# Each segment sum of the scan's loop issued twice into its bank

## Chip, cores and metric

One Trainium2 chip, all 8 of its cores. Cores 0 to 3 are one die, 4 to 7 the other. Each core runs the same program on its own inputs: two cores share one of the four sequences and divide it by halves from the attention on. The metric is the device time in microseconds of the slowest core.

## Reference, cut to what matters

Two layers over x of shape (4, 512, 512): a gated conditioning and a state-space block, a conditioning and a ternary feed-forward, a conditioning and attention, a conditioning and a second feed-forward. The change lies in the state-space block's scan, with 8 chunks of 64 tokens, 64 heads of 16 channels and a state of 128:

```
dA = dt * A;  dAc = cumsum(dA) within a chunk
seg  = dAc[..., l] - dAc[..., s]
Lmat = where(l >= s, exp(seg), 0)
y_diag = einsum('bclhn,bcshn,bclsh,bcshp->bclhp', C, B, Lmat, x * dt)
prev   = the chunks' states, carried from chunk to chunk with exp(dAc[last])
y_off  = einsum('bclhn,bclh,bchpn->bclhp', C, exp(dAc), prev)
y = y_diag + y_off + x * D
y = y * silu(z);  y = y * rsqrt(mean(y * y) + 1e-5) * norm_w;  out = y @ out_proj.T
```

## The kernel before

The program is a Bass program with one instruction stream for each engine, written out by hand, with semaphores between them. Activations lie with channels on the 128 partitions and the 512 tokens along the row. The state-space block (`mamba_phase`) projects, convolves, computes the chunks' states, and then runs the scan's loop over `HT` = 8 blocks `m` of 128 channels (8 heads each). A block has `TT` = 4 pieces `t` of 128 tokens (2 chunks), so 32 pieces `n = 4 m + t`.

For each piece there is:

- on TensorE a segment sum (`seg(n)`, L671): one matmul with 112 rows of bf16 that gives `seg` with its mask for 8 heads, 128 x 512 numbers, into one of three PSUM banks (`SEG_BANK` = 0, 2, 3). It is issued three pieces ahead, and waits for ScalarE to have read the bank (`act_exp`).
- on ScalarE its exponential into `m_late` (L898), one of four rooms.
- on VectorE the product with C times B (L1146, a masked tile).
- on TensorE the batch of piece `t` (L742): 16 small matmuls, 32 instructions in the profile, into `m_diag`.

For each block there is besides: the part of the carried states (`block_states`, L695: 7 matmuls of 64 columns, 14 instructions), the transposes of the next block's x (`block_x`, L683: 4), the decay's matmul (`block_decay`, L702), its exponential (L904), the scaled x (L1121, two halves, `by_dt`), and on VectorE the block sum (`block_sum`: L1131 and L1137, which ends with `dv_y`). GpSimd gates the block (L970, L973).

TensorE's order within block m is: batch 0, sum n+3; batch 1, sum, `block_states(m)`, `block_x(m+1)`; batch 2, sum; batch 3, sum; `block_decay(m+1)`. Block 0 has no `block_states` within the loop, as it is issued ahead of it behind the sums 0 to 2. The last block issues only one sum, and behind its batch 2 the first 3 of 8 input blocks of the output projection (L712). Batch 0 waits for the block sum before it (`dv_y`).

VectorE and GpSimd also do pieces of a later conditioning (`third`: clamps L209 and L210, scans L220, edges L234, the quotient L247) between the pieces of the loop, by the written lists `DVE_PIECES`, `ACT_PIECES` and `POOL_PIECES`; ScalarE adds sums of the feed-forward's weights (L1230). Behind the loop TensorE runs the output projection (L712) and the sums of squares (L707), and then the feed-forward follows.

"The convolution's tap on three engines" is a trait of this kernel's earlier part: two of the four taps are made by ScalarE, one of these is added by GpSimd, and two are made by VectorE.

Of the kernel before, what the change touches and what calls it, by code (L numbers as in the profile page):

```python
# [26 lines left out]
P = 128  # L27
# [362 lines left out]
def mamba_phase(nc, a, k):  # L390
# [6 lines left out]
    with ExitStack() as c:  # L397
        def sb(n, shape, dt=F32):
            return c.enter_context(nc.sbuf_tensor("m_" + n, shape, dt))

        def sem(n):
            return c.enter_context(nc.semaphore("m_" + n))
# [13 lines left out]
        seg_l = sb("seg_l", [P, HT, S], BF16)  # L416
        seg_r = sb("seg_r", [P, HT, HPT * CHUNK], BF16)
# [35 lines left out]
        bank = [c.enter_context(nc.psum_tensor(f"m_bank{i}", [P, 512], F32)) for i in range(5)]  # L453
# [14 lines left out]
        pe_in, pe_bt, pe_dt, pe_xt1, pe_cb, pe_cd, pe_st, pe_xt2, pe_yo, pe_ex, pe_seg, pe_yd, pe_ssq, pe_out = (  # L468
            sem("pe_" + n) for n in "in bt dt xt1 cb cd st xt2 yo ex seg yd ssq out".split())
# [18 lines left out]
        SEG_BANK, ROOMS = (0, 2, 3), 4  # L488

        SEG_ROWS, NPARTS, NMASK = 112, 24, 64  # L490
# [72 lines left out]
        def _(pe):  # L563
# [4 lines left out]
            def in_proj(first, width, out, tiles=range(CT)):  # L568
                for i in tiles:
                    mm = nc.tensor.matmul(out[0:width, :], win[:, i, first:first + width], cin[:, i, :],  # L570
                                          start=(i == 0), stop=(i == CT - 1))
                return mm
# [24 lines left out]
            for j in range(CT):  # L597
                pe.wait_ge(cond.ready, j + 1)
                for n in range(WAVE):
                    mm = in_proj(firsts[order[n]], width(order[n]), bank[n], (j,))  # L600
# [18 lines left out]
            for t in range(TT):  # L619
                mm = nc.tensor.transpose(bank[2][:, t * P:(t + 1) * P], xc[:, 8, t * P:(t + 1) * P], k.ident[:, :])  # L620
# [4 lines left out]
            for t in range(TT):  # L625
                for q in range(2):
                    s0 = (2 * t + q) * CHUNK
                    mm = nc.tensor.matmul(cbs[64 * q:64 * q + 64, t * CHUNK:(t + 1) * CHUNK],
                                          xc[:, 8, s0:s0 + CHUNK], xc[:, 9, s0:s0 + CHUNK], start=True, stop=True)
# [4 lines left out]
            for t in range(TT):  # L634
                mm = nc.tensor.transpose(bank[3][:, t * P:(t + 1) * P], dtd[:, t * P:(t + 1) * P], k.ident[:, :])
# [18 lines left out]
            for n in range(NCH - 1):  # L654
                t, q = n // 2, n % 2
                for h in range(2):
                    if n >= 2:
# [4 lines left out]
                                     start=True, stop=True).then_inc(pe_st, 1)  # L662

            def seg(n):


                m, t = n // TT, n % TT
                if n >= len(SEG_BANK):

                    pe.wait_ge(act_exp, n - len(SEG_BANK) + 1)  # L670
                nc.tensor.matmul(bank[SEG_BANK[n % len(SEG_BANK)]][:, :], seg_l[0:SEG_ROWS, m, t * P:(t + 1) * P], seg_r[0:SEG_ROWS, m, :],  # L671
                                 start=True, stop=True).then_inc(pe_seg, 1)

            def block_x(m):

# [42 lines left out]
            pe.wait_ge(scr, 16 + 6 * 16)  # L718
            pe.wait_ge(act_zc, HT)
            seg(0)  # L720
            block_x(0)

            pe.wait_ge(dv_st, 14)
            seg(1)
            seg(2)
            block_states(0)
            block_decay(0)
            for m in range(HT):
# [5 lines left out]
                for t in range(TT):  # L734
                    n = m * TT + t
# [3 lines left out]
                    for par in range(2):  # L739
                        for hp in range(4):  # L740
                            for q in range(2):
                                mm = nc.tensor.matmul(  # L742
                                    diag[32 * hp:32 * hp + 32, q, t * CHUNK:(t + 1) * CHUNK],
                                    xeo[64 * q:64 * q + 64, m % 2, par, t, 32 * hp:32 * hp + 32],
                                    lmat[64 * q:64 * q + 64, n % ROOMS, 2 * hp + par, :], start=(par == 0), stop=(par == 1))
# [1470 lines left out]
```

## Time and profile before

| | |
|---|---|
| median of 3 runs | 559.45 us (558.19 to 559.76) |
| the profiled execution's own time | 561.77 us |
| its span, slowest core (3) | 560.0 us |
| cores 0 to 3 | 556.9 to 560.0 us |
| cores 4 to 7 | 548.1 to 550.6 us |
| TensorE busy, core 3 | 441.3 us (79%) |
| VectorE busy | 392.9 us (70%) |
| ScalarE busy | 257.1 us (46%) |
| GpSimd busy | 224.9 us (40%) |

The granted clock is TensorE's share of its full speed of 2.4 GHz: 0.50 is 1.2 GHz. Busy time of TensorE is modelled at the ends of matmuls, so the distance from one start to the next tells more than a single duration. A wait is the idle time of an engine ahead of an instruction, put down to what ended it.

### The profile page before, as it was taken

To read this page: it belongs to the slowest core of one execution; us is meant where nothing else is said; L and a number is where in the kernel's file an instruction comes from. 1 tells how busy PE (TensorE), PEld (TensorE's weight loads), DVE (VectorE), ACT (ScalarE), POOL (GpSimd) and SP (SyncE) were. 2 spreads that over 40 slices of the span, in tenths; PEclk is the share of its full clock that TensorE was granted. 3 is DMA by queue.
4 is the path that set the end of the run, shared out by engine and by line. 5 is a ranking of instruction groups with operands and counts; after the bars stand their busy time and mean duration, and the time that the engine had idled before them with its cause. 6 is when DMAs were issued, how large, how long until landed. Compare 5 with 4: busy or idle time off the path is not lost. (4 is left out here: it accounts for less than half of the span.)

```text
span 560.0 us, 7251 instructions; the slowest of 8 cores (548.1 to 560.0 us)
## 1 busy us (share of the span) xinstructions
PE 441.3 (79%) x2630; PEld 245.4 (44%) x2630; DVE 392.9 (70%) x639; ACT 257.1 (46%) x442; POOL 224.9 (40%) x214
## 2 busy tenths in 40 slices
PE   0269998779788888997374748799996789999977
PEld 0023433244456556342221423344784355565655
DVE  5997799746697898488789998303406786668643
ACT  4424623660545566373779946211113434544521
POOL 5773645627354576635042341001214643333300
PEclk9997998959755555887567667678997889999999
DMA  7990002000940000800760000096033100000001
GB/s 205 322 235 10 2 15 28 0 0 1 278 156 2 22 2 2 298 2 0 225 225 0 3 0 1 7 325 195 1 76 97 54 0 2 1 1 1 2 1 37
DMA packets 11944, 39.67 MB, mean 71 GB/s; under 512 B 4164, under 2 KB 6596, under 8 KB 10244
## 3 DMA queue, kind: packets, MB, share of 16 engines
q1 hardware_dynamic: 11620, 33.96, 20.8%
q10 hardware_dynamic: 288, 5.24, 2.7%
q8 instruction: 21, 0.34, 0.2%
q14 instruction: 15, 0.12, 0.1%
HBM read 35.33 MB, written 0.72 MB: 64 GB/s over the span
## 5 line engine op out<-in xcount | busy, mean ns | idle before, releaser
L570 PE MATMUL m_bank<-cin,big 128*128 128x512 f32 (+1 forms) x88 | 45.4, 661 | 24.3 <-DVE cin L247 24.3
L1912 POOL TENSOR_SCALAR work<-work,a_total 128x128 f32<-128x128 f32 (+3 forms) x64 | 36.0, 565 | 64.1 <-DVE a_total L1961 64.1
L1877 ACT ACTIVATE work<-a_bank,a_nmax 128x128 f32<-128x128 f32 (+3 forms) x64 | 33.7, 527 | 56.7 <-DVE a_nmax L1956 56.1
L1956 DVE TENSOR_REDUCE a_nmax<-a_bank 128x1 f32<-128x128 f32 (+3 forms) x64 | 30.9, 484 | 19.3 <-PE a_bank L1773 19.1
L898 ACT ACTIVATE m_late<-m_bank 128x512 f32<-128x512 f32 x32 | 18.9, 594 | 52.0 <-PE m_bank L671 52.0
L220 DVE TENSOR_TENSOR_SCAN work<-dve_bank,edges,work 128x512 f32<-128x512 f32 x32 | 39.8, 1273 | 0.6
L570 PEld LDWEIGHTS m_bank<-cin,big 128*128 128x128 f32 (+1 forms) x88 | 17.1, 204 | 51.0 <-issue 44.0
L220 DVE TENSOR_TENSOR_SCAN work<-dve_bank,work 128x512 f32<-128x512 f32 x32 | 37.7, 1206 | 0.9 <-POOL work L165 0.9
L1771 PE MATMUL a_bank<-a_keys,a_q 64*128 64x128 f32 (+3 forms) x128 | 28.1, 518 | 10.4 <-ACT work L1877 10.3
L1368 PE MATMUL f_bank<-big,f_xq 128*128 128x512 bf16 x64 | 23.2, 536 | 14.7 <-ACT f_h L1452 11.5
L570 PE MATMUL m_diag<-cin,big 128*128 128x512 f32 x64 | 31.1, 626 | 4.0 <-ACT m_y L833 4.0
L1815 PE MATMUL a_bank<-a_q,big 128*128 128x256 f32 x128 | 33.4, 388 | 0.2 <-ACT a_q L1865 0.2
L1901 POOL TENSOR_TENSOR work<-work,a_rope 128x512 f32<-128x512 f32 x8 | 12.7, 1616 | 50.7 <-DMA work<-work 27.7
L742 PE MATMUL m_diag<-m_late,m_xeo 64*32 64x64 f32 x1024 | 21.6, 307 | 11.6 <-DVE m_late L1146 6.0
L1786 PE MATMUL a_bank<-ident,work 128*128 128x128 f32 x160 | 27.9, 283 | 2.7 <-DVE work L1970 2.7
L1970 DVE COPY work<-a_bank 128x128 f32<-128x128 f32 (+3 forms) x48 | 22.9, 477 | 7.9 <-PE a_bank L1786 7.8
L1749 PE MATMUL a_bank<-big,wq 128*128 128x256 f32 x128 | 28.2, 382 | 0.0
L1749 PEld LDWEIGHTS a_bank<-big,wq 128*128 128x128 f32 x128 | 24.6, 192 | 4.0 <-issue 0.6
L742 PEld LDWEIGHTS m_diag<-m_late,m_xeo 64*32 64x32 f32 x1024 | 14.3, 153 | 25.1 <-issue 25.0
L1392 PE MATMUL f_bank<-big,f_hq 128*128 128x512 bf16 x64 | 21.4, 508 | 4.8 <-ACT work L1475 4.8
L695 PEld LDWEIGHTS m_bank<-m_xc,work 128*128 128x128 f32 x112 | 24.8, 323 | 0.8 <-issue 0.2
L695 PE MATMUL m_bank<-m_xc,work 128*128 128x64 f32 x112 | 24.2, 407 | 0.0
(309 smaller groups left out, 1061.8 us busy)
## 6 DMA issues: line engine op xcount, KB each, us to landing
big<-in_w1T SPq DMA_DIRECT2D x1, 4096.0 KB, 19.5
work<-in_w2T SPq DMA_DIRECT2D x2, 2048.0 KB, 9.4
wq<-in_wq SPq DMA_DIRECT2D x1, 4096.0 KB, 20.5
big<-in_wo ACTq DMA_DIRECT2D x1, 4096.0 KB, 22.5
big<-in_winT SPq DMA_DIRECT2D x1, 2688.0 KB, 17.5
big<-in_winT SPq DMA_DIRECT2D x1, 2048.0 KB, 19.9
m_wout<-in_woutT SPq DMA_DIRECT2D x1, 2048.0 KB
m_y<-in_fT SPq DMA_DIRECT2D x4, 256.0 KB, 4.5
```

Of the source, the lines that this page charges most:

```text
L220: nc.vector.tensor_tensor_scan(self.pair[:, x, q, way], decay, self.pair[:, x, q, way], begin, ALU.mult, ALU.add).then_inc(self.scanned, 1)
L570: mm = nc.tensor.matmul(out[0:width, :], win[:, i, first:first + width], cin[:, i, :], start=(i == 0), stop=(i == CT - 1))
L695: mm = nc.tensor.matmul(bank[STATE_BANK][:, n * CHUNK:(n + 1) * CHUNK], prev[:, n - 1, m * P:(m + 1) * P], xc[:, 9, n * CHUNK:(n + 1) * CH ...
L742: mm = nc.tensor.matmul(diag[32 * hp:32 * hp + 32, q, t * CHUNK:(t + 1) * CHUNK], xeo[64 * q:64 * q + 64, m % 2, par, t, 32 * hp:32 * hp + ...
L1368: mm = nc.tensor.matmul(m1_ps[n % 3][:, :], xq[:, t, i, :], w1q[:, i, o * 512:(o + 1) * 512], start=(i == 0), stop=(i == CT - 1))
L1749: mm = nc.tensor.matmul(out[:, h * OWN:(h + 1) * OWN], wq[:, i, m * P:(m + 1) * P], cin_own[:, i, :], start=(i == 0), stop=(i == CT - 1))
L1771: nc.tensor.matmul(bank[(n + par) % 3][:, 0:w], q[rows, i, t * P:(t + 1) * P], keys[rows, i // 2, 0:w], start=True, stop=False)
L1786: mm = nc.tensor.transpose(bank[3 + n % 2][:, j * P:(j + 1) * P], probs[:, n % NP_, j * P:(j + 1) * P], k.ident[:, :])
L1815: mm = nc.tensor.matmul(to, wo[:, 2 * i + h, o * P:(o + 1) * P], heads[:, :, h, :], start=False, stop=(i == QD - 1 and h == 1 and o % 2 == 1))
L1877: nc.scalar.activation(probs[:, n % NP_, 0:w], bank[n % 3][:, 0:w], ACT.Exp, bias=nmax[:, n % 8:n % 8 + 1], accum_out=total[:, n % 8:n % 8 ...
L1912: nc.gpsimd.tensor_scalar(probs[:, n % NP_, 0:w], probs[:, n % NP_, 0:w], total[:, n % 8:n % 8 + 1], 1.0, ALU.mult, ALU.mult).then_inc(poo ...
L1956: nc.vector.tensor_reduce(nmax[:, n % 8:n % 8 + 1], bank[n % 3][:, 0:w], AX.X, ALU.max, negate=True).then_inc(dv_max, 1)
```

## The change

In `seg(n)` the same matmul, with the same operands and the same bank, is issued twice, one behind the other, each with `start=True`, so the second writes over what the first has written. The semaphore `pe_seg` is raised by the second alone. The result is the same. Everything else stays.

```diff
-                nc.tensor.matmul(bank[SEG_BANK[n % len(SEG_BANK)]][:, :], seg_l[0:SEG_ROWS, m, t * P:(t + 1) * P], seg_r[0:SEG_ROWS, m, :],
-                                 start=True, stop=True).then_inc(pe_seg, 1)
+                for again in range(2):
+                    mm = nc.tensor.matmul(bank[SEG_BANK[n % len(SEG_BANK)]][:, :], seg_l[0:SEG_ROWS, m, t * P:(t + 1) * P], seg_r[0:SEG_ROWS, m, :],
+                                          start=True, stop=True)
+                mm.then_inc(pe_seg, 1)
```

## Rows read from the trace of the kernel before

**Rows 1.** Spans and mean granted clock of the cores and dies.
```profile
core 3: 560.0 us, clock 0.809
...
die 0 (median of its cores): 558.9 us, clock 0.813
die 1 (median of its cores): 549.0 us, clock 0.852
```

**Rows 2.** Busy time by stage: stretch, length, engines, PEclk, DMA; core 3, then 4.
```profile
160.00:220.00 60.00, 51.44 (x896) 34.09 (x896) 50.92 (x70) 35.68 (x60) 34.06 (x27) 0.50 0.04 11
...
229.50:262.00 32.50, 32.50 (x68) 13.85 (x67) 25.36 (x24) 17.46 (x15) 21.36 (x9) 0.85 0.24 86
...
160.00:220.00 60.00, 50.28 (x868) 34.40 (x869) 51.52 (x70) 37.29 (x61) 34.78 (x27) 0.56 0.04 11
...
227.00:255.00 28.00, 27.90 (x67) 12.25 (x67) 22.64 (x22) 16.18 (x14) 18.70 (x8) 1.00 0.27 99
```

**Rows 3.** Waits of the loop, 140 to 232 us, core 3: total, times, longest.
```profile
ACT m_late L898 <- PE m_bank L671: 52.0, 21, 19.3
...
DVE m_xeo L1121 <- PE m_bank L683: 8.2, 7, 2.8
PE m_diag L742 <- DVE m_late L1146: 6.0, 7, 1.3
PE m_diag L742 <- DVE m_yt L1137: 5.6, 4, 2.6
```

**Rows 4.** The changed line's instructions: ns min/median/max, first and last start.
```profile
L671 PEld LDWEIGHTS m_bank<-m_seg_r,m_seg_l x32: 96/105/105, 139.8 to 218.0; 112*128 112x128 bf16 x32
L671 PE MATMUL m_bank<-m_seg_r,m_seg_l x32: 379/609/609, 140.2 to 218.0; 112*128 112x512 bf16 x32
```

**Rows 5.** Core 3 in order of time, one block of the loop: start, length, instruction.
```profile
183.57 0.68 PE L742 MATMUL m_diag<-m_late,m_xeo 64*32 64x64 f32 x32
...
184.44 0.69 DVE L1137 TENSOR_TENSOR m_acc<-m_diag,m_t 128x512 f32<-128x512 f32 x1
...
187.77 0.68 PE L742 MATMUL m_diag<-m_late,m_xeo 64*32 64x64 f32 x32 [1.30 <-DVE m_late L1146]
...
188.38 0.61 PE L671 MATMUL m_bank<-m_seg_r,m_seg_l 112*128 112x512 bf16 x1
...
188.79 3.09 PE L695 MATMUL m_bank<-m_xc,work 128*128 128x64 f32 x14
189.77 1.27 DVE L1146 TENSOR_TENSOR m_late<-m_late,dve_bank 128x512 f32<-128x512 f32 x2
...
191.67 1.06 PE L683 MATMUL m_bank<-ident,m_xc 128*128 128x128 f32 x4
```

**Rows 6.** Core 4 in order of time, 200 to 210 us.
```profile
200.10 1.06 PE L683 MATMUL m_bank<-ident,m_xc 128*128 128x128 f32 x4
...
204.30 0.39 PE L671 MATMUL m_bank<-m_seg_r,m_seg_l 112*128 112x512 bf16 x1
...
206.45 0.46 PE L742 MATMUL m_diag<-m_late,m_xeo 64*32 64x64 f32 x32 [1.76 <-DVE m_late L1146]
...
206.84 0.61 PE L671 MATMUL m_bank<-m_seg_r,m_seg_l 112*128 112x512 bf16 x1
...
207.24 3.09 PE L695 MATMUL m_bank<-m_xc,work 128*128 128x64 f32 x14
```

**Rows 7.** Core 2 in order of time, the loop's start.
```profile
144.63 0.60 PE L671 MATMUL m_bank<-m_seg_r,m_seg_l 112*128 112x512 bf16 x2 [1.64 <-DVE work L1110]
...
145.07 1.67 PE L695 MATMUL m_bank<-m_xc,work 128*128 128x64 f32 x14
...
148.31 0.60 PE L683 MATMUL m_bank<-ident,m_xc 128*128 128x128 f32 x4
```

**Rows 8.** Core 3 in order of time, the loop's end.
```profile
223.55 4.29 PE L712 MATMUL m_bank<-m_y,m_wout 128*128 128x512 f32 x6
...
228.41 0.69 DVE L1137 TENSOR_TENSOR m_acc<-m_diag,m_t 128x512 f32<-128x512 f32 x1 [4.12 <-issue]
```

## The prediction

> **What bounds the kernel now.** I read the spans of the cores first, then the stages of the slowest core, the waits of the scan's loop, the line that is changed, and at last single blocks of the loop in order of time.
>
> The spans: core 3 is the slowest with 560.0 us, the profiled execution took 561.77 us, so 1.8 us lie around the span. The median of the three runs is 559.45 us. The cores of die 0 need 558.9 us and those of die 1 549.0 us, with 0.81 against 0.85 of TensorE's clock granted [rows 1]. So whatever the change does must be read on die 0.
>
> The stages: the loop runs from the first segment sum at 140 us [rows 4] to the last block's sum (L1137) at 228.4 us [rows 8]. In its steady middle, 160 to 220 us, core 3 has TensorE busy 51.4 of 60 us at a granted clock of 0.50, which is 1.2 GHz of 2.4, and VectorE busy 50.9 us [rows 2]. Neither is full: two engines hand work to each other and each is late in turn. Behind the loop TensorE is busy for all of 229.5 to 262 us [rows 2] with the output projection, so a microsecond won or lost at the end of the loop is passed on whole.
>
> The waits of the loop [rows 3]: ScalarE waits 52.0 us for the segment sums, 21 times. It costs nothing by itself, for three banks let the sums run up to three pieces ahead, and the longest wait of 19.3 us is the one before the loop. What is on the path is VectorE's wait for the transposes of the next block (L1121 for L683): 8.2 us in seven times, 1.17 us each. In the other direction TensorE waits 6.0 us for VectorE's masked tiles and 5.6 us for its block sums, 11.6 us together. So a block has a stretch that TensorE sets (batch of piece 1, segment sum, fourteen state matmuls of L695, four transposes of L683) and a stretch that VectorE sets (block sum, scan, masked tile).
>
> **The change, part by part.** Nothing is moved or removed and no wait is added. 32 matmuls are added, each 512 columns bf16, each with a weight load of 0.10 us [rows 4]. The semaphore that ScalarE waits for comes from the second one.
>
> *Price of one.* At 1.2 GHz the next matmul starts 0.41 us behind the segment sum (188.38 to 188.79) [rows 5], and 512 columns at 1.2 GHz are 0.43 us; I take 0.42. At 2.4 GHz two sums and their follower lie 0.44 us apart (144.63 to 145.07) [rows 7], so 0.22 each. If the weight load isn't hidden behind the first matmul, 0.10 us is added; in the pair of [rows 7] it is hidden, so I take nothing for it.
>
> *Where they lie.* Each block has four. One sits between the batch of piece 1 and the state matmuls, in the stretch that TensorE sets: it is paid each of the seven times, 7 x 0.42 = 2.9 us. One sits between the batches of pieces 2 and 3. In the blocks whose block sum starts just behind the batch of piece 3 (183.57 + 0.68 = 184.25, sum at 184.44 [rows 5]) there are 0.19 us of slack, so 0.23 us is paid, three times: 0.7 us. In the other blocks VectorE runs a scan there and is late by itself; nothing is paid. The two others (behind pieces 3 and 0) are followed by TensorE's waits for VectorE, 11.6 us in all [rows 3], or some 1.4 us a block against 0.84 us added: hidden. If that cover went they would cost 14 x 0.42 = 5.9 us more. At the start, the sums of pieces 1 and 2 lie ahead of the first state matmuls, mostly at 2.4 GHz, and two more ahead of block 1's transposes: 2 x 0.22 + 2 x 0.42 = 1.3 us. Sum at 1.2 GHz: 2.9 + 0.7 + 1.3 = **4.9 us**. The bounds of this term: nothing (all hidden) and 32 x 0.52 = 16.6 us (all on the path, loads too).
>
> ScalarE gets its sums at most 0.84 us later; it has 52.0 us of waiting there, and three banks of lead. No DMA is issued differently.
>
> *What the added columns do to the clock.* This is the second term, and the trace shows both levels. In the middle of the loop five of the eight cores stay at 0.50 throughout, of which core 3 is shown; core 4 has the most, 0.56 [rows 2]. In core 4 a segment sum takes 0.39 us at 204.30, so the clock has risen there, and the next one, at 206.84, takes 0.61 us again [rows 6]. Before the rise the engine had done the transposes of 200.10, two batches and two segment sums closely packed; before the fall it had stood still 1.76 us for VectorE. So the loop sits close beneath the point where the clock rises, and the change packs the dense stretch further. I expect rises behind most blocks.
>
> What a rise is worth depends on which stretch it covers. In core 4 it covered the stretch that VectorE sets, and the state matmuls behind it took 3.09 us as before [rows 6]: worth next to nothing. Where it covers the state matmuls and transposes, they take 1.67 and 0.60 us [rows 7] instead of 3.09 and 1.06 us. With these a block like that of [rows 5] goes: batch at 187.8, 0.40; two sums 0.44; states 1.61; transposes 0.60, so done at 190.9, while VectorE ends its two masked tiles at 189.77 + 1.27 = 191.04. Its wait is gone and VectorE is the bound. So a covered block gives back its wait of 1.17 us and the 0.42 us of the second sum: **1.59 us**. Bounds: no block covered, nothing; all seven, 11.1 us.
>
> I take two and a half of seven covered: the stretch between the dense one and the next state matmuls now holds four segment sums where it held two, but it keeps its idle time, behind which the clock fell in core 4. Give-back 2.5 x 1.59 = 4.0 us. Net: 4.9 - 4.0 = **+0.9 us**. On the profiled execution's own 561.77 us that is 562.7; on the median 559.45 it is 560.35, and I say **560.3 us**.
>
> One rule of the Trainium skill speaks against the change. In the trace, core 3 has a mean granted clock of 0.85 in the output projection and core 4 has 1.00 [rows 2], with the same matmuls. By "TensorE: Matmul & The Clock Gate", Part 1, a peak-current limiter takes a whole die to 13/16 of the clock once three of its cores run dense matmuls; the trace agrees, as all of die 0 is slow there and die 1 is not. What denser matmuls ahead of that stage would do by this rule is the third rival below.
>
> **The rivals.** A change of 0.3%, 1.7 us, is about what a measurement of this kernel can tell from none.
>
> *The clock stays down (slower).* The rise covers at most one block's state matmuls. For it: the one rise of [rows 6] was over before the state matmuls, and the idle time that it fell behind stays. Against it: the loop is close to the rising point already. The sum is 4.9 us with none covered and 3.3 us with one: 562.8 to 564.4 us. It decides when fewer than two blocks are covered (4.9 - 2 x 1.59 = 1.7).
>
> *The clock stays up (faster).* From 4.2 covered blocks on (4.9 - 4.2 x 1.59 = -1.8). With all seven, and the last block's first output matmuls (4.29 us for six [rows 8], 2.6 us at 2.4 GHz, by 0.43 us each) too: 4.9 - 11.1 - 1.7 = -7.9, so 551.5 us. For it: core 2's first block runs at 2.4 GHz through its state matmuls [rows 7]. Against it: 1.76 us of idleness a block.
>
> *The lower ceiling comes earlier (slower).* If die 0 fell to 0.81 from the first output matmul on instead of a mean of 0.85, 32.5 us become 32.5 x 0.85 / 0.81 = 34.1: +1.6 on top of +0.9, so 562.0 us. Against it: the loop itself mostly runs at 1.2 GHz.
>
> *The second matmul isn't felt.* It is dropped, or lies wholly in TensorE's waits: 559.45 us. Against it: VectorE's wait for L683 is there seven of seven times.
>
> **How the numbers follow.** Likeliest, some blocks covered: 0.44, its own range 557.8 to 561.8 us. Clock down 0.28. Clock up 0.20. Ceiling earlier 0.05. Not felt 0.03. Within 0.3%: 0.44 + 0.03, less 0.02 for the likeliest case's own edges, is 0.45. Slower: 0.28 + 0.05 = 0.33. Faster: 0.20 + 0.02 = 0.22. The range reaches up to the slower rival's 564.4, and down to two thirds of the way to the faster one's 551.5, which is 554: about one in ten is left out on each side.
>
> **What would show it.** The step on the price: twice as many L671 matmuls, 64, and 0.42 us more between the batch of piece 1 and the state matmuls where the clock is 0.50. The step on the clock: between 160 and 220 us a granted clock of 0.6 to 0.75 in place of 0.50; below 0.56 the slower rival holds, above 0.85 the faster one. The step on the path: VectorE's wait for L683 stays near 8 us in sum (1.6 us in an uncovered block, none in a covered one). The step on the end: L1137 of the last block about 0.9 us later than 228.4, and the output projection as long as before. I would be wrong above all through the number of covered blocks: each is 1.59 us, and it hangs on a clock that jumps between two levels.

## Result and the profile after

| | before | after |
|---|---|---|
| median of 20 runs each, on one chip | 557.62 us (555.06 to 559.76) | 559.72 us (556.82 to 561.97) |
| ratio | | 1.0034, 95% interval 1.0018 to 1.0051 |
| profiled execution, its own time | 561.77 us | 561.26 us |
| its span, slowest core | 560.0 us, core 3 | 559.5 us, core 6 |

The medians are 2.1 us apart; the ratio gives 1.9 us, with 1.0 to 2.8 us as its interval: just outside the 0.3% below which the prediction speaks of "the same". The forecast was +0.9 us. In some executions the cores of a die show a lower clock than the others for most of the time; ratios and intervals here are made without these. Behind the single number stand two effects of opposite sign, and a third thing that the forecast left out. All lines of the changed kernel are two or three numbers further down: the segment sum is now L672, its exponential L900, the masked tile L1148, the block sum L1139, the scaled x L1123, the batches L744, the state matmuls L697, the transposes L685.

The two profiled executions can't be set against each other by their spans: the one of before has die 0 at a lower clock than die 1 [rows 1], with 330.9 to 332.6 us behind the loop against 322.2 to 325.4, the one after has both dies alike.

```profile
core 0: 556.0 us, clock 0.841
...
core 2: 549.8 us, clock 0.854
...
core 6: 559.5 us, clock 0.848
...
die 0 (median of its cores): 553.4 us, clock 0.851
die 1 (median of its cores): 555.4 us, clock 0.851
```

What can be compared is the loop. From the first segment sum to the start of the last block sum it takes, on the mean of the eight cores, 87.3 us before and 89.7 us after. The slowest core went from 88.3 to 92.0 us, and the fastest from 86.3 to 85.9. So the loop became longer by 2.4 us, and its cores now lie 6.1 us apart instead of 2.0. Of the 2.4 us, 1.6 lie ahead of the first block sum, where two executions of one kernel differ by more than 1 us, and 1.0 in the six steps behind it (the table below).

The busy time by stage of three cores after, in the steady middle of the loop, to be held against [rows 2] (stretch, length, busy time of PE, PEld, DVE, ACT, POOL with instructions, granted clock, DMA share, GB/s). Core 0:

```profile
160.00:220.00 60.00, 54.46 (x883) 33.11 (x882) 47.87 (x67) 33.52 (x56) 31.69 (x25) 0.59 0.04 11
```

Core 2:

```profile
160.00:220.00 60.00, 49.56 (x960) 30.30 (x959) 52.90 (x73) 39.15 (x64) 36.61 (x28) 0.76 0.06 15
```

Core 6, with the output projection behind the loop as second row:

```profile
160.00:220.00 60.00, 51.59 (x863) 32.74 (x861) 49.29 (x68) 34.78 (x58) 32.72 (x25) 0.68 0.05 15
231.50:264.50 33.00, 30.92 (x68) 13.45 (x68) 26.15 (x26) 17.14 (x15) 21.38 (x9) 0.91 0.20 80
```

The granted clock in the loop rose on every core, to 0.66 on the mean of the eight (0.51 before). How much work was done in the same 60 us is in the counts: core 2 issued 960 matmul instructions and 73 of VectorE, core 0 only 883 and 67. Core 2 is ahead and core 0 behind, with the same program.

The changed line in core 6, against [rows 4]:

```profile
L672 PEld LDWEIGHTS m_bank<-m_seg_r,m_seg_l x64: 95/100/118, 139.6 to 221.3; 112*128 112x128 bf16 x64
L672 PE MATMUL m_bank<-m_seg_r,m_seg_l x64: 377/564/634, 140.1 to 221.5; 112*128 112x512 bf16 x64
```

The second matmul wasn't dropped: there are 64. The waits of core 6 from 140 to 234 us, against [rows 3] (total us, times, longest):

```profile
ACT m_late L900 <- PE m_bank L672: 54.3, 21, 19.3
...
DVE m_xeo L1123 <- PE m_bank L685: 8.1, 6, 3.2
PE m_diag L744 <- DVE m_late L1148: 6.3, 7, 1.5
PE m_diag L744 <- DVE m_yt L1139: 5.6, 3, 2.9
```

The total of VectorE's wait for the transposes hardly moved, from 8.2 to 8.1 us. That looks like "nothing happened". In truth single waits became longer (3.16 us below) and others fell away. In core 2 the same wait is 5.5 us in four. The average of 1.17 us also hides that two kinds of block alternate. Two of them in core 3 of the kernel before:

```profile
182.53 0.75 DVE L1121 TENSOR_TENSOR m_xeo<-m_bank,m_dtt 128x256 f32<-128x256 f32 x2 [0.40 <-PE m_bank L683]
...
192.76 0.76 DVE L1121 TENSOR_TENSOR m_xeo<-m_bank,m_dtt 128x256 f32<-128x256 f32 x2 [1.72 <-PE m_bank L683]
```

(One, at 171.95 us, takes 2.85.) Where the clock stays down, the change makes 0.82 us of the 0.40, as at 164.07 us below, and 2.15 of the 1.72 (core 0 at 193.83 us): 0.42 us more in either kind.

Two stretches in order of time show both kinds of block. First core 6, a block at 1.2 GHz, against [rows 5]:

```profile
163.96 0.68 PE L744 MATMUL m_diag<-m_late,m_xeo 64*32 64x64 f32 x32
164.07 0.76 DVE L1123 TENSOR_TENSOR m_xeo<-m_bank,m_dtt 128x256 f32<-128x256 f32 x2 [0.82 <-PE m_bank L685]
...
164.57 1.03 PE L672 MATMUL m_bank<-m_seg_r,m_seg_l 112*128 112x512 bf16 x2
...
165.53 0.68 PE L744 MATMUL m_diag<-m_late,m_xeo 64*32 64x64 f32 x32
...
166.39 0.69 DVE L1139 TENSOR_TENSOR m_acc<-m_diag,m_t 128x512 f32<-128x512 f32 x1 [0.44 <-PE m_diag L744]
...
169.72 0.68 PE L744 MATMUL m_diag<-m_late,m_xeo 64*32 64x64 f32 x32 [0.43 <-DVE m_late L1148]
...
170.34 1.04 PE L672 MATMUL m_bank<-m_seg_r,m_seg_l 112*128 112x512 bf16 x2
...
171.16 3.09 PE L697 MATMUL m_bank<-m_xc,work 128*128 128x64 f32 x14
...
174.05 1.06 PE L685 MATMUL m_bank<-ident,m_xc 128*128 128x128 f32 x4
...
175.15 0.76 DVE L1123 TENSOR_TENSOR m_xeo<-m_bank,m_dtt 128x256 f32<-128x256 f32 x2 [3.16 <-PE m_bank L685]
...
178.18 0.69 DVE L1139 TENSOR_TENSOR m_yt<-m_diag,m_t 128x512 f32<-128x512 f32 x1
```

Two sums and their follower lie 0.82 us apart (170.34 to 171.16), twice the 0.41 us of [rows 5], so the second one costs 0.41 us, and its weight load is hidden. VectorE waits 3.16 us for the transposes. From block sum to block sum this step takes 178.18 - 166.39 = 11.79 us. The kernel before needs 11.36 us for a step of this kind, and 11.5 to 11.6 for the first of them.

Then core 2, where the clock is up through the state matmuls:

```profile
162.37 0.69 DVE L1139 TENSOR_TENSOR m_acc<-m_diag,m_t 128x512 f32<-128x512 f32 x1 [0.19 <-PE m_diag L744]
...
166.09 0.61 PE L672 MATMUL m_bank<-m_seg_r,m_seg_l 112*128 112x512 bf16 x2
...
166.53 1.67 PE L697 MATMUL m_bank<-m_xc,work 128*128 128x64 f32 x14
...
168.04 0.61 PE L685 MATMUL m_bank<-ident,m_xc 128*128 128x128 f32 x4
...
168.68 0.76 DVE L1123 TENSOR_TENSOR m_xeo<-m_bank,m_dtt 128x256 f32<-128x256 f32 x2 [0.72 <-PE m_bank L685]
...
171.72 0.69 DVE L1139 TENSOR_TENSOR m_yt<-m_diag,m_t 128x512 f32<-128x512 f32 x1
...
175.09 1.67 PE L697 MATMUL m_bank<-m_xc,work 128*128 128x64 f32 x14
...
178.78 0.75 DVE L1123 TENSOR_TENSOR m_xeo<-m_bank,m_dtt 128x256 f32<-128x256 f32 x2
...
180.70 0.69 DVE L1139 TENSOR_TENSOR m_acc<-m_diag,m_t 128x512 f32<-128x512 f32 x1
```

The same instructions take 1.67 and 0.61 us in place of 3.09 and 1.06. The steps are 9.35 and 8.98 us, and in the second VectorE doesn't wait for the transposes at all.

These distances between block sums, read in all eight cores of each kernel, are the measure used from here on. Blocks alternate, since VectorE's pieces do, so an uncovered pair of steps (one in which the clock gives nothing back) is before 9.46 + 11.36 = 20.82 us, and after 10.28 + 11.78 = 22.06 us. A covered step is 8.97 us in place of 10.28, or 10.55 down to 9.35 us in place of 11.78.

### The profile page after: what moved, and what is told of

Same layout as the page of the kernel before. It is cut to its first block and busy times, and to the rows that moved or that the text cites. A ratio compares the mean times of both kernels' runs of the same rounds, so it can differ in the third digit from the quotient of the medians.

```text
span 559.5 us, 7309 instructions; the slowest of 8 cores (549.8 to 559.5 us)
## 1 busy us (share of the span) xinstructions
PE 436.1 (78%) x2656; PEld 243.2 (43%) x2662; DVE 393.0 (70%) x639; ACT 257.1 (46%) x442; POOL 225.3 (40%) x214
## 5 line engine op out<-in xcount | busy, mean ns | idle before, releaser
L900 ACT ACTIVATE m_late<-m_bank 128x512 f32<-128x512 f32 x32 | 19.0, 594 | 54.6 <-PE m_bank L672 54.3
L1370 PE MATMUL f_bank<-big,f_xq 128*128 128x512 bf16 x62 | 21.3, 510 | 16.2 <-ACT f_h L1454 12.4
L1788 PE MATMUL a_bank<-ident,work 128*128 128x128 f32 x160 | 29.2, 294 | 2.3 <-DVE work L1972 2.3
L744 PE MATMUL m_diag<-m_late,m_xeo 64*32 64x64 f32 x1024 | 18.8, 274 | 12.4 <-DVE m_late L1148 6.3
L672 PE MATMUL m_bank<-m_seg_r,m_seg_l 112*128 112x512 bf16 x64 | 26.4, 508 | 1.6 <-DVE work L1112 1.6
L697 PEld LDWEIGHTS m_bank<-m_xc,work 128*128 128x128 f32 x112 | 24.1, 315 | 2.2 <-issue 1.4
L744 PEld LDWEIGHTS m_diag<-m_late,m_xeo 64*32 64x32 f32 x1024 | 12.5, 135 | 27.9 <-issue 27.8
L1148 DVE TENSOR_TENSOR m_late<-m_late,dve_bank 128x512 f32<-128x512 f32 x32 | 21.1, 669 | 3.9 <-ACT m_late L900 3.9
```

The source lines that it names most:

```text
L672: mm = nc.tensor.matmul(bank[SEG_BANK[n % len(SEG_BANK)]][:, :], seg_l[0:SEG_ROWS, m, t * P:(t + 1) * P], seg_r[0:SEG_ROWS, m, :], start=T ...
L697: mm = nc.tensor.matmul(bank[STATE_BANK][:, n * CHUNK:(n + 1) * CHUNK], prev[:, n - 1, m * P:(m + 1) * P], xc[:, 9, n * CHUNK:(n + 1) * CH ...
L744: mm = nc.tensor.matmul(diag[32 * hp:32 * hp + 32, q, t * CHUNK:(t + 1) * CHUNK], xeo[64 * q:64 * q + 64, m % 2, par, t, 32 * hp:32 * hp + ...
L1788: mm = nc.tensor.transpose(bank[3 + n % 2][:, j * P:(j + 1) * P], probs[:, n % NP_, j * P:(j + 1) * P], k.ident[:, :])
```

## The experiments

All ratios are to the kernel before, with runs of it on the same chip. "Start" is from the first segment sum to the first block sum; "six steps" goes from there to the seventh block sum, and "last step" to the eighth. The numbers are means over the eight cores of each kernel's profiled execution. The clock is the granted one from 160 to 220 us, also a mean over cores. The loop of before stands for all chips, as the kernel before was profiled once.

| kernel | sums behind pieces 1, 2 | behind 3, 0 | clock | start | six steps | last step | loop (cores) | ratio |
|---|---|---|---|---|---|---|---|---|
| before | 1 | 1 | 0.51 | 13.0 | 62.5 | 11.8 | 87.3 (86.3 to 88.3) | |
| the change | 2 | 2 | 0.66 | 14.6 | 63.5 | 11.7 | 89.7 (85.9 to 92.0) | 1.0034 |
| the change again | 2 | 2 | 0.62 | 13.2 | 64.4 | 11.9 | 89.6 (85.3 to 91.8) | 0.9997 |
| hidden ones doubled | 1 | 2 | 0.52 | 11.7 | 62.2 | 12.2 | 86.1 (84.5 to 89.8) | 1.0007 |
| path ones doubled | 2 | 1 | 0.58 | 12.3 | 66.1 | 12.0 | 90.4 (88.8 to 93.8) | 1.0078 |
| first of two with 24 rows | 2 | 2 | 0.50 | 13.1 | 67.2 | 11.9 | 92.2 (90.7 to 95.1) | 1.0134 |
| hidden ones four times | 1 | 4 | 0.75 | 13.9 | 58.5 | 12.6 | 85.0 (80.8 to 88.3) | 0.9971 |
| hidden ones three times | 1 | 3 | 0.69 | 13.4 | 58.8 | 12.3 | 84.5 (78.6 to 90.2) | 0.9934 |
| all three times | 3 | 3 | 0.86 | 14.5 | 57.4 | 11.8 | 83.7 (80.3 to 87.7) | 1.009 |
| hidden three, third chip | 1 | 3 | 0.69 | 13.9 | 59.4 | 12.1 | 85.3 (83.1 to 87.7) | none |
| all three, third chip | 3 | 3 | 0.84 | 14.2 | 59.8 | 11.7 | 85.7 (81.6 to 90.3) | none |

The spacing at the start varies by more than 1 us between executions of one kernel, as the two rows of the change show, so this column carries little.

### Only the two sums that lie in TensorE's waits doubled

```diff
-                for again in range(2):
+                for again in range(2 if n >= 3 and n % TT in (2, 3) else 1):
```

> Only the sums issued behind the batches of pieces 3 and 0 are issued twice, 14 or so of 32, those that I held to lie in TensorE's waits for VectorE. Theory A (a second sum on the path costs 0.42 us, a second sum in a wait costs nothing, and added columns lift the clock in some blocks): no cost, one to three blocks covered at 1.2 to 1.6 us each, so a ratio of 0.993 to 0.998 to the kernel before, granted clock between 160 and 220 us about 0.55 to 0.65. Rival B (the price of the matmuls alone decides, the clock gives nothing back): 1.000 to 1.001. Rival C (these sums aren't hidden): 1.003 or more, VectorE's sum of waits for TensorE up by 3 us or more.

Measured: 1.0007 (0.9982 to 1.0032), 563.47 against 563.29 us. Most steps stay at 9.46 and 11.36 us, to the hundredth; the last step is 0.35 us longer on the mean. Core 0 in the loop, then one of its stretches in time:

```profile
160.00:220.00 60.00, 56.63 (x883) 35.51 (x883) 51.08 (x70) 35.06 (x58) 33.47 (x26) 0.50 0.14 46
```

```profile
188.10 1.03 PE L672 MATMUL m_bank<-m_seg_r,m_seg_l 112*128 112x512 bf16 x2
...
189.58 0.68 PE L744 MATMUL m_diag<-m_late,m_xeo 64*32 64x64 f32 x32 [0.45 <-DVE m_late L1148]
```

Behind the doubled sum TensorE still waits 0.45 us for VectorE. So the hidden half of the change costs nothing in the six steps, as forecast. The gain that was expected with it (0.993 to 0.998) did not come: rival B holds, as by itself this half leaves the clock at 0.52.

### Only the other two doubled

```diff
-                for again in range(2):
+                for again in range(1 if n >= 3 and n % TT in (2, 3) else 2):
```

> The complement: only the sums behind the batches of pieces 1 and 2, and the three ahead of the loop, are issued twice. Theory A: the whole price of 4.9 us, less one to two covered blocks, so a loop longer by 2 to 4 us and a ratio of 1.003 to 1.007, that is worse than with all doubled. Rival B: the price alone, the same as with all doubled, 1.003 to 1.004. Rival C (hidden ones are not hidden): below 1.002.

Measured: 1.0078 (1.0047 to 1.0109), 568.41 us, so a little above the expected range and clearly above rival B. The price of the six steps is here: uncovered steps are 10.28 and 11.79 us, +0.82 and +0.43. Three pairs make 3.7 us, and the six steps are longer by 3.5 us (66.05 against 62.51) on the mean. At the start, where the sums ahead of the loop are doubled too, nothing is paid (12.3 against 13.0 us). Core 3 in the loop, and two places of its order in time:

```profile
160.00:220.00 60.00, 51.92 (x844) 34.07 (x844) 47.16 (x66) 32.21 (x54) 32.38 (x25) 0.56 0.11 35
```

```profile
177.94 0.50 PE L744 MATMUL m_diag<-m_late,m_xeo 64*32 64x64 f32 x32 [1.13 <-DVE m_yt L1139]
...
178.37 0.44 PE L672 MATMUL m_bank<-m_seg_r,m_seg_l 112*128 112x512 bf16 x1
...
180.31 1.03 PE L672 MATMUL m_bank<-m_seg_r,m_seg_l 112*128 112x512 bf16 x2
...
181.13 3.09 PE L697 MATMUL m_bank<-m_xc,work 128*128 128x64 f32 x14
```

The clock is up at 178.37, in the stretch that VectorE sets, and down again before the state matmuls, as in [rows 6]: a rise there is worth nothing. With two of each, this half alone gives a clock of 0.58, the free half alone 0.52, and both 0.62 to 0.66. The free half does lift the clock alone when it is larger, as the kernels with three and four of each show.

### Same time on the array, few rows at work

The first matmul of each pair takes 24 of the 112 rows. It is overwritten by the second, so the result of the pair stays that of one full sum.

```diff
-                for again in range(2):
+                for rows in (NPARTS, SEG_ROWS):
-                    mm = ... seg_l[0:SEG_ROWS, m, ...], seg_r[0:SEG_ROWS, m, :], ...
+                    mm = ... seg_l[0:rows, m, ...], seg_r[0:rows, m, :], ...
```

> Each sum is issued twice as in the change, but the first of each pair reads only 24 of the 112 rows; the second, whole one writes over it, so the output stays. TensorE's time per pair is the same. Theory A in the form that the clock follows the array's work, not its time: the clock stays near 0.50 to 0.55 between 160 and 220 us, no block is covered, and the full price shows: 4 to 5 us, a ratio of 1.007 to 1.009, steps from block sum to block sum of 10.2 and 11.8 us throughout. Rival B (the clock follows the time that the engine is busy, whatever the rows): as the change, 1.003, clock 0.65.

Measured: 1.0134 (1.0102 to 1.0167), 569.5 us against 563.29, above the expected 1.007 to 1.009. The loop takes 92.2 us, 4.9 us more than before and 2.5 us more than with the change; what the time grew by beyond that lies outside the loop and was not taken apart. All eight cores have a clock of 0.50 throughout. First the windows of core 3, then its order in time, then the line's instructions in core 5:

```profile
160.00:220.00 60.00, 59.39 (x821) 34.93 (x820) 46.26 (x64) 32.26 (x53) 31.89 (x25) 0.50 0.03 11
```

```profile
179.95 1.14 PE L672 MATMUL m_bank<-m_seg_r,m_seg_l 24*128 24x512 bf16 x2
...
180.88 3.09 PE L697 MATMUL m_bank<-m_xc,work 128*128 128x64 f32 x14
```

```profile
L672 PE MATMUL m_bank<-m_seg_r,m_seg_l x64: 430/604/608, 143.3 to 224.7; 24*128 24x512 bf16 x32, 112*128 112x512 bf16 x32
```

This is the price without any give-back, and it settles two points. TensorE is busy for 59.4 of 60 us and the clock does not move, so the clock does not follow its busy time alone; with 112 rows in the same place it does move. (Whether it is the number of rows or what the added rows hold was not told apart.) And the price is real on the path: the six steps are 67.2 us. Here a pair with its follower takes 0.93 us (179.95 to 180.88) against 0.82 us for two equal ones, so the steps (10.49 and 11.89) hold 0.1 to 0.2 us more than the change's and this experiment overstates the price by some 1.0 us (3 x 0.21 + 3 x 0.11).

### The hidden ones four times

```diff
-                for again in range(2):
+                for again in range(4 if n >= 3 and n % TT in (2, 3) else 1):
```

> The sums behind the batches of pieces 3 and 0 are issued four times each, the others once, so TensorE's waits for VectorE are filled: 3 more sums each, 1.3 us at 1.2 GHz and 0.65 us at 2.4 GHz. Theory A: the clock doesn't fall behind the wait and is up for the state matmuls in most blocks: 4 to 7 covered, 5 to 9 us less, a ratio of 0.985 to 0.992, clock above 0.8. Rival B: no gain, and where three sums are longer than the wait some 0.3 us a block more, 1.000 to 1.005. Rival D (denser work brings the lower ceiling of 0.81 into the loop or earlier behind it): clock of 0.81 in the loop and the gain cut by a third.

Measured: 0.9971 (0.9945 to 0.9997), 561.28 against 563.29 us. Core 4 in the loop:

```profile
160.00:220.00 60.00, 50.92 (x980) 32.01 (x980) 54.89 (x75) 38.95 (x64) 38.58 (x30) 0.78 0.05 13
```

With the clock at 0.75, 31 of the 48 steps take at most 9.6 us, and the six are 4.0 us shorter than before: the clock does shorten this loop. It isn't free of a price: a block that stays uncovered takes 12.38 us in place of 11.36, and the last step 12.6 in place of 11.8. With a start of 13.9 us in place of 13.0 the whole loop is 2.3 us shorter. The expected 0.985 to 0.992 with a clock above 0.8 was too much.

The median of the time fell by 2.0 us. Over the executions compared, the mean core went from 557.9 to 552.0 us and the fastest from 552.3 to 544.3, but the slowest from 561.4 to 559.5. In the profiled execution the stretch behind the loop, from the last block sum to the end, takes 320.7 to 321.7 us in die 1 and in cores 0 and 1, and 329.4 and 331.0 us in cores 2 and 3. In the kernel with the hidden ones doubled, on the same chip, it takes 332 to 333 us in seven cores and 328.8 in the eighth. So of the 5.9 us that the mean core gained, the loop accounts for 2.3 by the profiles; the rest lies outside it, and these two profiles put it behind the loop. Whether the denser loop had a part in that isn't shown, and so the ratio of 0.9971 can't be put down to the loop alone.

### The hidden ones three times, all of them three times, and the change again

Three kernels on a second chip:

```diff
-                for again in range(2):
+                for again in range(3 if n >= 3 and n % TT in (2, 3) else 1):
```

> The sums behind the batches of pieces 3 and 0 three times each, the others once. Theory A (the clock follows the array's work; sums in TensorE's waits cost nothing, those on the path do): two more sums are 0.84 us at 1.2 GHz, within the wait of 1.3 us, so a block that isn't covered costs nothing where four each cost about 1 us (steps of 12.4 in place of 11.4). Fewer blocks covered than with four each: clock 0.6 to 0.7 between 160 and 220 us, mean loop 84 to 86 us, a ratio of 0.994 to 0.999. Rival (only four each fill the wait and keep the clock up): as with two each, clock 0.52, ratio 1.000.

```diff
-                for again in range(2):
+                for again in range(3):
```

> Every sum three times. Price at 1.2 GHz twice that of the change: steps of 11.1 and 12.2 us, a loop of 96 us, ratio 1.015 if the clock gave nothing. Theory A: the clock is up for nearly the whole loop, so two more sums on the path cost 0.43 us each time at 2.4 GHz and the state matmuls and transposes halve: steps of 9.0 to 9.6 us, mean loop 80 to 84 us, so more work is faster than the change and than before, ratio 0.990 to 0.998, clock above 0.8 between 160 and 220 us. Rival B (rises miss the state matmuls however dense the rest): steps above 11 us and 1.010 or more. Rival D (0.81 in the loop on three or more cores of a die): 1.000 or a little above.

The change unaltered:

> The change itself, unaltered, for a second trace of it beside the two others. Theory A: mean clock 0.6 to 0.7 between 160 and 220 us, steps of 10.3 and 11.8 us where a block isn't covered and of 9.0 and 10.6 where it is, the cores of one execution 3 to 6 us apart in the length of the loop, ratio 1.002 to 1.005. If the first result was chance: 1.000.

Measured: hidden three 0.9934 (0.9864 to 1.0004), all three 1.009 (1.003 to 1.015), the change 0.9997 (0.9944 to 1.0051). This chip scatters more (the kernel before ran from 551.9 to 575.6 us), and the ratio of the change says no more than that it agrees with the one measured first. That of the hidden three rests on three of its 12 executions; the median of all 12 is 566.37 us against 559.08 us before, so it is no proof of a gain. The expected 0.990 to 0.998 of all three times was missed. An uncovered block with the hidden three takes 11.69 us, 0.33 more than before, where nothing was expected.

All three times has the shortest loop on the mean, 83.7 us, with twice the change's added matmuls, and yet a ratio above 1. Its cores:

```profile
core 0: 541.5 us, clock 0.902
...
core 2: 553.0 us, clock 0.863
core 3: 553.8 us, clock 0.859
```

The stretch from the loop's end to the kernel's end, first in core 0, then in core 2:

```profile
221.30:541.50 320.20, 251.61 (x1176) 148.39 (x1176) 212.67 (x400) 150.45 (x264) 100.30 (x108) 0.89 0.19 63
```

```profile
222.00:553.00 331.00, 267.14 (x1170) 155.16 (x1176) 211.80 (x400) 150.43 (x264) 99.19 (x108) 0.83 0.20 61
```

The two cores leave the loop within 1 us of each other. The same matmuls then keep TensorE busy for 15.5 us more in core 2, and the core ends 11.5 us later. That is more than the 3.6 us that this loop gained on the mean core (87.3 to 83.7). The kernel before has such cores too (330.9 to 332.6 us behind the loop in its die 0), so this shows what the lower clock costs, and not that the change brings it.

### Three times again, on a third chip

The two kernels of the last section without a change:

> The sums behind the batches of pieces 3 and 0 three times, the others once, for a second time, as the first interval reached from 0.986 to 1.000. Theory A: the six steps between block sums 58 to 60 us together against 62.5 before, ratio 0.992 to 0.998. If the first result was chance: 1.000.

> Every sum three times, for a second time, with the question why the loop was 3.6 us shorter and the time 0.9% longer. Theory A1 (the gain of the loop is there on each core, and is lost behind it on the cores of a die or a pair that run under the lower ceiling of 0.81 there): the fastest core of an execution is below that of the kernel before by 2 to 4 us, the slowest above it, stretches behind the loop of 320 to 322 us on cores at full clock and 328 to 333 us under the ceiling, ratio 1.000 to 1.010. Rival (the stretch behind the loop is longer by itself after a denser loop): more than 322 us on all cores.

Measured: 8 runs each with medians of 567.45 and 564.09 us against 555.73 us before (11 runs), but no ratio, for only one run of the first (551.5 us) and two of the second (553.8 us both) could be compared. These two are inconclusive as timings. Their loops agree with the ones of the second chip (the table). The profile of the second, an execution of 553.78 us, has 320.3 to 321.5 us behind the loop on all eight cores, so the denser loop does not by itself lengthen what follows, and the rival in its expectation is out. The profile of the first shows the lower clock long behind the loop. Core 6:

```profile
360.00:420.00 60.00, 60.00 (x177) 38.93 (x176) 17.25 (x20) 8.28 (x14) 12.71 (x8) 0.81 0.45 126
420.00:540.00 120.00, 111.73 (x594) 66.17 (x594) 77.30 (x218) 49.91 (x141) 40.47 (x68) 0.81 0.07 18
```

Core 0 of the same execution:

```profile
360.00:420.00 60.00, 57.32 (x190) 36.75 (x188) 19.25 (x23) 10.59 (x17) 12.70 (x8) 0.91 0.46 126
```

It is the same stage, with 0.81 against 0.91 of the clock, and core 6 still has 0.81 up to 540 us. Whether the denser loop brings this lower clock on more often stays open. Executions with a core at 562 us or more were, on the second and third chip, 6 of 40 before, 6 of 12 of the change, 16 of 20 of the hidden three and 9 of 20 of all three; on the chip of the first four experiments they were 8 of 26 before, 6 of 12 of the hidden two and 1 of 12 of the hidden four. No experiment held the loop's density and the stretch behind it apart.

## Why the prediction was right, and where it was off

The forecast was 560.3 us, +0.9 on 559.45; measured were 559.72 us, +2.1 on a median of 557.62 for the kernel before. The time is within its range, and the mechanism is the one that it named as the likeliest: a price on the path, and a clock that gives it back in some blocks. That 560.3 and 559.72 lie so close is in part luck, as the larger cost met a lower starting point. By its own border of 0.3% the outcome with the highest chance (within it, 0.45) was just missed: 1.0034 is on the slower side, which had 0.33. Step by step:

**Price of one matmul.** 0.42 us forecast, 0.41 us measured (half of 170.34 to 171.16), weight load hidden.

**Where they lie.** Right for the sum behind piece 1 (the 11.36 us step grew by 0.42) and for the two hidden ones (steps unchanged when they alone are doubled). Wrong for the sum between pieces 2 and 3. The prediction took 0.19 us of slack off it, from the distance between the batch's end and the block sum [rows 5], and charged 0.23 us. The shorter kind of step grew by 0.82 us, of which VectorE's longer wait for the transposes (0.40 to 0.82 us) is 0.42, so this sum cost 0.40. The 0.19 us was no slack: it is the time that a finished batch takes to release VectorE, which is there after as well (in core 6 the batch ends at 165.53 + 0.68 = 166.21 us, the block sum starts at 166.39). So this term was 3 x 0.40 = 1.2 us in place of 0.7. Against that, the last step grew by nothing where 0.42 had been charged (11.8 and 11.7 us). Six steps and the last: 3.6 forecast, 3.7 measured.

**Start.** +1.3 forecast, +1.6 in the profiled execution, +0.2 in the one on the second chip, +0.1 with the few rows and -0.7 with the path ones doubled, which pay nearly the same there: no run shows this term, as the spread is larger than the term.

**What the clock does.** Forecast was a granted clock of 0.6 to 0.75; measured 0.66 and 0.62. The reason given, that the change packs the dense stretch further, held, and the experiments add to it: neither half alone reaches this clock (0.58 and 0.52), and 24 rows in place of 112 in the added matmuls keep it at 0.50.

**What a covered block gives.** 1.59 us forecast; 10.28 - 8.97 = 1.31 us measured in the one kind of block, 1.2 to 2.4 us in the other. The 1.59 was worked out from a mean wait of 1.17 us that no steady block has (0.40 and 1.72).

**How many are covered.** This is the term that was mis-sized. Of seven blocks, 2.5 were taken. In the six steps, those shorter by 1 us or more than an uncovered one are 14 of 48 in the eight cores, 1.75 a core, eight of them in cores 1 and 2; others are shorter by less. With the price of 3.7 us on 62.5 the six steps would take 66.2 us. The eight cores needed 65.5, 60.6, 60.6, 64.5, 65.4, 63.4, 64.0 and 63.8 us, so they got back between 0.7 and 5.6 us, 2.7 us on the mean, where 4.0 had been taken; on the second chip it was 1.8 (66.2 - 64.4). By the prediction's own 1.59 us, 2.7 is 1.7 blocks, fewer than the two below which it said that its slower rival decides. The sum is 3.7 + 1.6 - 2.7 = +2.6 us, less 0.1 for the last step: 2.5, and the loops' mean grew by 2.4. The give-back is what was left over, so this sum is no check by itself.

**The step that the prediction did not make.** It charged the mean give-back to the core that sets the time. The cores run the same program and yet catch the clock in different blocks; the time is that of the slowest of eight, and the slowest loops after (cores 0, 3 and 4 with 92.0, 91.7 and 91.8 us) are those that got least back in the six steps (0.7, 1.7 and 0.8 us). The mean loop grew by 2.4 us, the slowest by 3.7, and the measured time by 1.9 (1.0 to 2.8) us. It lies near the mean's growth, not the slowest loop's; that the slowest loop and the slowest remainder need not fall on one core would explain it, but is only argued. With 1.6 us of the mean's growth at the unsteady start, the agreement of 2.4 and 1.9 may be chance too.

**The signs.** The last block sum was forecast 0.9 us later than 228.4. Core 3 has it at 230.5 us, 2.1 later; the latest of the eight cores is at 231.5 us (core 6). VectorE's wait for the transposes was forecast near 8 us in sum, and is 8.1; but its single waits in uncovered blocks are 0.82 and 2.15 us (3.16 in one), and 0.72 or none in covered ones, where 1.6 and none were expected.

**The output projection.** Forecast as long as before. Core 6 needs 33.0 us at a clock of 0.91 and core 3 before 32.5 us at 0.85, both with 68 matmuls; the stretch behind the loop takes 325.3 to 328.1 us on all eight cores after (326.2 on the mean), and 322.2 to 332.6 before (327.3). So the prediction's rival that the lower ceiling comes earlier did not hold in the profiled execution of the change. Where the ceiling falls on a part of the cores, it decides the time: in the profiled execution with all sums three times, cores 2 and 3 lie 11 to 12 us behind core 0. The Trainium skill says in "TensorE: Matmul & The Clock Gate", Part 1, that a peak-current limiter takes a whole die to 13/16 of the clock; this case agrees with the level (0.81 in a stretch with TensorE busy for all 60 us), but not on the whole die: with all sums three times, cores 2 and 3 have a granted clock of 0.81 from 228 to 260 us, and core 1 of the same die 0.99.

## What to carry to other kernels

A matmul that is issued a second time into the same bank costs its columns once more where TensorE sets the pace, and nothing where it waits anyway; so put added work of this kind behind the instructions that are followed by a wait (1.0007 for two more a block there, 1.0078 for two on the path). Don't take a gap of 0.2 us between two engines for slack before you have seen it close: here it was the hand-over. Don't average a wait over blocks of two kinds. On eight cores a gain that comes from the clock is not the gain of the mean core: read the slowest of them, and read what the same clock does in the dense stage that follows.

## What was not expected of the hardware

- The granted clock does not follow busy time alone: TensorE busy for 59.4 of 60 us with the added matmuls on 24 rows stays at 0.50, and the change, with 112 rows in their place, reaches 0.66 with less busy time (49.6 to 54.5 us).
- Twice the added matmuls (three of each) gave a shorter loop than none: 83.7 and 85.7 us in two profiles, against 87.3 us, on the mean of the cores.
- The lower ceiling of 0.81 falls on a die or on a pair of its cores, and costs some 10 us of the 320 us behind the loop (329.4 and 331.0 against 321.5 us in one die, with the hidden ones four times).
- Cores with the same program come to lie up to 6.1 us apart in it once the clock moves, where they were 2.0 us apart with the clock mostly down; for the hidden ones three times it is 11.6 us.
